# RWKV-type block on eight cores: spreading the prefix matrices by groups of eight chunks, and a back stage in two halves of the own steps

### What does this kernel compute?

```python
# block b: per batch and head (H = 16 heads of N = 8)
def step(wkv, x):
    d, a, knt, rk, vt, rt = x
    tmp = jnp.einsum('bhj,bhjk->bhk', a * knt, wkv)
    wkv = d[..., None] * wkv - knt[..., None] * tmp[:, :, None, :] + vt[..., None] * rk[:, :, None, :]
    return (wkv, jnp.einsum('bhij,bhj->bhi', wkv, rt))
wkv0 = jnp.zeros((B, H, N, N), queries.dtype)
_, out_t = jax.lax.scan(step, wkv0, xs)
out = jnp.swapaxes(out_t, 0, 1)
bonus = jnp.sum(rh * rkh, -1, keepdims=True) * 0.2 * vh * bonus_mult.reshape(1, 1, H, N)
out = (out + bonus).reshape(B, T, C)
mu = jnp.mean(out, -1, keepdims=True)
var = jnp.mean((out - mu) ** 2, -1, keepdims=True)
out = (out - mu) / jnp.sqrt(var + 1e-06) * ln_g + ln_b
out = out * gate
out = _mlp(out, oW1, ob1, oW2, ob2)      # C=128 -> 153 -> 128, exact gelu
```

### What does the change do?

Five things. (1) Each of the four spreads carries all eight columns of eight chunks instead of two columns of 32 chunks, in 8 matmuls of 64 columns instead of 2 of 256; spreads 0 and 2 serve the first set of links, 1 and 3 the second, and each link waits only for the spread that it reads. (2) The transpose of "onward" and that of "gathered" are two operations, and the spreads wait for the first alone. (3) The transpose of the hops' result is placed by the planner with the back stage. (4) The back stage from "y0" to the residual, and the layer norm's statistics ahead of the last pass, run in two halves of four own steps (128 tokens) each. The local output, scaled and with the bonus, is prepared ahead ("later_own"), and TensorE adds it in PSUM by a product with the identity. (5) The tables of the planner (durations, fillers, leads) are new, and so the order of instructions can differ on all engines.

```diff
-WARM = {"start": (10, None), ("in", 0): (5, None), ("wo",): (6, None), ("in", 1): (1, None), ("in", 2): (3, None), ("in", 3): (2, None),
-        ("mid_T", 0): (14, None), ("mid_T", 1): (25, None), ("gate", 0): (2, None), ("spread", 0): (5, None), ("blocks",): (59, None),
-        ("back",): (57, None), ("back_T",): (10, None), ("o_hid",): (4, None), ("o_out",): (1, None), ("ffn", 4): (8, None),
-        ("route", 4): (3, None)}
+WARM = {"start": (10, None), ("in", 0): (5, None), ("wo",): (6, None), ("in", 2): (10, None), ("k", 0): (4, None),
+        ("mid_T", 0): (14, None), ("mid_T", 1): (25, None), ("gate", 0): (2, None), ("tok_low", 3): (2, None), ("blocks",): (29, None),
+        ("back", 0): (38, None), ("back", 1): (10, None), ("back_T", 0): (2, None), ("o_hid", 0): (2, None), ("o_out", 0): (1, None),
+        ("o_out", 1): (1, None), ("ffn", 4): (9, None), ("route", 4): (3, None)}
...
-    op("dve", "turned", (2,), ("hop_copy", NC - 2), ("turned", 1))
+
+
+def spread_of(u, c):
+
+    return 2 * (c // GROUP) + u
 
 
 def plan_prefix_chain():
 
-    op("dve", "turned", (0,), ("cut",) + END_OF_PREFIX, gathered_by(*END_OF_PREFIX))
+    op("dve", "turned", (0,), ("cut",) + END_OF_PREFIX)
+    op("dve", "turned", (3,), gathered_by(*END_OF_PREFIX))
     for n in range(4):
         op("pe", "spread", (n,), ("turned", 0), ("picks",), takes=[(("spread", n), ("chain_in", n))])
         op("act", "chain_in", (n,), ("spread", n))
     for c in range(HALF):
         for u in (0, 1):
-            op("dve", "link_mul", (u, c), ("chain_in", 3), ("link", u, c - 1) if c else ("chain_start",))
+            op("dve", "link_mul", (u, c), ("chain_in", spread_of(u, c)) if c % GROUP == 0 else None, ("link", u, c - 1) if c else ("chain_start",), ("turned", 3), ("later_own",))
             op("dve", "link", (u, c), ("link_mul", u, c))
 
 
 def plan_back():
+    op("dve", "later_own", (), ("read", STEPS // READ - 1), ("bonus",), ("own_cum",))
+    op("dve", "turned", (2,), ("hop_copy", NC - 2), ("turned", 1))
...
     op("dve", "joined", (), ("onto_own",), ("turned", 2))
-    op("dve", "y0", (), ("joined",), ("read", STEPS // READ - 1))
-    op("dve", "through", (), ("y0",))
-    op("dve", "back_out", (), ("through",), ("bonus",), ("own_cum",))
     op("act", "gelu_table", (1,), ("stitch_copy",), ("own_gate",))
-    op("pe", "back_turn", (), ("back_out",), takes=[(("back",), ("back_norm", 0))])
-    turn("back", 0, ("back_turn",))
-    op("pe", "back_T", (0,), ("back_norm", 0), takes=[(("back_T",), ("back_z",))])
-    op("act", "back_z", (), ("back_T", 0))
-    op("dve", "gated", (), ("back_z",))
-    op("pe", "o_hid", (), ("gated",), takes=[(("o_hid",), ("o_gelu",))])
-    op("act", "o_gelu", (), ("o_hid",), ("gelu_table", 1))
-    op("act", "exp_table_2", (), ("o_gelu",))
+    for i in range(TILES):
+        op("dve", "y0", (i,), ("joined",), ("read", STEPS // READ - 1), ("through", i - 1) if i else None)
+        op("dve", "through", (i,), ("y0", i))
+        op("dve", "back_out", (i,), ("through", i), ("later_own",))
+        op("pe", "back_turn", (i,), ("back_out", i), takes=[(("back", i), ("back_norm", i))])
+        op("dve", "back_stats", (i,), ("back_turn", i))
+        op("pool", "back_rstd", (i,), ("back_stats", i))
+        op("dve", "back_norm", (i,), ("back_rstd", i))
+        op("pe", "back_T", (i,), ("back_norm", i), takes=[(("back_T", i), ("back_z", i))])
+        op("act", "back_z", (i,), ("back_T", i))
+        op("dve", "gated", (i,), ("back_z", i))
+        op("pe", "o_hid", (i,), ("gated", i), takes=[(("o_hid", i), ("o_gelu", i))])
+        op("act", "o_gelu", (i,), ("o_hid", i), ("gelu_table", 1))
+        op("pe", "o_out", (i,), ("o_gelu", i), takes=[(("o_out", i), ("back_add", i))])
+        op("dve", "back_add", (i,), ("o_out", i))
+    op("act", "exp_table_2", (), ("o_gelu", TILES - 1))
     op("act", "silu_table", (), ("exp", FFNS - 1))
-    op("pe", "o_out", (), ("o_gelu",), takes=[(("o_out",), ("back_add",))])
-    op("dve", "back_add", (), ("o_out",))

 def plan_all():
...
             def chain_in(n):
                 act.wait_ge(*done("spread", n))
-                act.activation(chain[:, :, :, 2 * n:2 * n + 2].rearrange("p c i j -> p j i c"),
-                               bank("spread", n)[:].rearrange("p (j i c) -> p j i c", j=2, i=N), ACT.Copy).then_inc(S["chain_in"], 1)
+                first = GROUP * (n // 2) + HALF * (n % 2)
+                act.activation(chain[:, first:first + GROUP, :, 0:N].rearrange("p c i j -> p j i c"),
+                               bank("spread", n)[:].rearrange("p (j i c) -> p j i c", j=N, i=N), ACT.Copy).then_inc(S["chain_in"], 1)
 
...
             def spread(n):
 
                 pe.wait_ge(*done("turned", 0))
                 pe.wait_ge(*done("picks"))
                 dst = take("spread", n)
-                mm(dst[:, 0:TOK], pick[:, 2 * n, :], fin_T)
-                mm(dst[:, TOK:2 * TOK], pick[:, 2 * n + 1, :], fin_T).then_inc(S["spread"], 1)
+                first = GROUP * (n // 2) + HALF * (n % 2)
+                for j in range(N):
+                    ins = mm(dst[:, N * GROUP * j:N * GROUP * (j + 1)], pick[:, j, :], fin_T.rearrange("p (i c) -> p i c", c=NC)[:, :, first:first + GROUP])
+                ins.then_inc(S["spread"], 1)
...
-            def back_turn():
-                pe.wait_ge(*done("back_out"))
-                dst = take("back")
-                for i in range(TILES):
-                    ins = pe.transpose(tile(dst, i), tile(o_ch, i), ident[:])
-                ins.then_inc(S["back_turn"], 1)
-
-            def o_hid():
-                pe.wait_ge(*done("gated"))
-                dst = take("o_hid")
-                mm(dst[:, 0:TOK], pack[:, OW1_AT:OW1_AT + P], o_lane[:])
-                mm(dst[0:ER, TOK:2 * TOK], pack[:, OW1_AT + P:OW1_AT + EH], o_lane[:]).then_inc(S["o_hid"], 1)
-
-            def o_out():
-                pe.wait_ge(*done("o_gelu"))
-                dst = take("o_out")
-                for i in range(TILES):
-                    mm(tile(dst, i), tile(hid[:, 1, :], i), w2(3), stop=False)
-                    ins = mm(tile(dst, i), tile(hid[0:97, 3, :], i), pack[0:97, O2R_AT:O2R_AT + C], start=False)
-                ins.then_inc(S["o_out"], 1)
+            def back_turn(i):
+
+                pe.wait_ge(*done("back_out", i))
+                dst = take("back", i)[:, 0:C]
+                pe.wait_ge(*done("later_own"))
+                mm(dst, tile(bonus, i), ident[:], stop=False)
+                mm(dst, tile(o_ch, i), ident[:], start=False).then_inc(S["back_turn"], 1)
+
+            def turn_back(i):
+                pe.wait_ge(*done("back_norm", i))
+                pe.transpose(take("back_T", i)[:, 0:P], normed["back"][:, 0, i, :], ident[:]).then_inc(S["back_T"], 1)
+
+            def o_hid(i):
+                pe.wait_ge(*done("gated", i))
+                dst = take("o_hid", i)
+                mm(dst[:, 0:P], pack[:, OW1_AT:OW1_AT + P], tile(o_lane, i))
+                mm(dst[0:ER, P:2 * P], pack[:, OW1_AT + P:OW1_AT + EH], tile(o_lane, i)).then_inc(S["o_hid"], 1)
+
+            def o_out(i):
+                pe.wait_ge(*done("o_gelu", i))
+                dst = take("o_out", i)[:, 0:C]
+                mm(dst, tile(hid[:, 1, :], i), w2(3), stop=False)
+                mm(dst, tile(hid[0:97, 3, :], i), pack[0:97, O2R_AT:O2R_AT + C], start=False).then_inc(S["o_out"], 1)
...
+                elif u == 0:
+                    dve.wait_ge(*done("cut", *END_OF_PREFIX))
+                    dve.transpose(fin_T, onward[:]).then_inc(S["turned"], 1)
                 else:
-                    dve.wait_ge(*done("cut", *END_OF_PREFIX))
                     dve.wait_ge(*done(*gathered_by(*END_OF_PREFIX)))
-                    step.inc(dve.transpose(fin_T, onward[:]))
-                    step.wait()
                     dve.transpose(chain[:, :, :, N].rearrange("p c i -> p i c"), gathered[:].rearrange("p (i k) -> p i k", i=N)).then_inc(S["turned"], 1)
...
             def link_mul(u, c):
+                if c % GROUP == 0:
+                    dve.wait_ge(*done("chain_in", spread_of(u, c)))
                 if c == 0:
-                    dve.wait_ge(*done("chain_in", 3))
-                    dve.wait_ge(*done("turned", 0))
+                    dve.wait_ge(*done("turned", 3))
                     dve.wait_ge(*done("chain_start"))
+                    dve.wait_ge(*done("later_own"))
                 else:
...
-            def first_read():
-
-                dve.wait_ge(*done("joined"))
+            def later_own():
 
                 dve.wait_ge(*done("read", STEPS // READ - 1))
-                for h in range(HL):
-                    r = own_reads[:, :, h * N:(h + 1) * N]
-                    step.inc(dve.tensor_tensor(big[:, h].rearrange("p (s j k) -> p s j k", s=STEPS, j=N),
-                                               w0[:, :, h * N:(h + 1) * N].unsqueeze(1).broadcast_to((P, STEPS, N, N)),
```

(130 more changed lines are left out.)

72 lines of the change are left out of this document (42 added, 30 removed), and 7 rows, old and new, of the table LEAD.

### Where does the old version spend its time?

How to read it: one execution, slowest core, us unless ns; L and a number is a source line. 1 busy time by engine, 2 the same in 40 slices (tenths; PEclk the granted TensorE clock), 3 DMA queues, 4 the chain that set the end, 5 groups by cost and what they waited for, 6 DMA issues and landing times. The chain is left out here.

```text
span 344.0 us, 6748 instructions; the slowest of 8 cores (341.0 to 344.0 us)
## 1 busy us (share of the span) xinstructions
PE 326.5 (95%) x2473; PEld 313.5 (91%) x2473; DVE 244.7 (71%) x630; ACT 153.0 (44%) x283; POOL 139.4 (41%) x199
## 2 busy tenths in 40 slices
PE   8898899999999999999999999979989999789996
PEld 8688799999999999999998999869989999589996
DVE  3688867444436999899999998968973978244433
ACT  0961326325579477953277534382114020352220
POOL 3296992000111376665343369976960000100000
PEclk9999899999999999999999999695558999999999
DMA  6995000000000000000000000000000000000000
GB/s 156 320 328 209 3 0 3 3 0 2 0 2 0 2 3 0 3 0 3 0 2 0 3 1 2 0 3 0 1 2 0 0 3 2 0 2 0 2 0 17
DMA packets 3776, 9.24 MB, mean 27 GB/s; under 512 B 672, under 2 KB 1312, under 8 KB 3616
## 3 DMA queue, kind: packets, MB, share of 16 engines
q1 hardware_dynamic: 3456, 8.54, 7.8%
q10 hardware_dynamic: 288, 0.28, 0.3%
HBM read 8.69 MB, written 0.13 MB: 26 GB/s over the span
## 5 line engine op out<-in xcount | busy, mean ns | idle before, releaser
L1258 PE MATMUL bank<-z_hi,w_lo 128*128 128x256 f32 x320 | 99.5, 311 | 0.7 <-DVE h_buf L1679 0.4
L1258 PE MATMUL bank<-z_lo,w_hi 128*128 128x256 f32 x320 | 90.5, 283 | 0.0
L1258 PE MATMUL bank<-z_hi,w_hi 128*128 128x256 f32 x320 | 90.3, 282 | 0.0
L1258 PE MATMUL bank<-w_down,h_buf 128*128 128x128 f32 x640 | 83.6, 275 | 0.0
L1110 ACT ACTIVATE s_buf<-bank 128x512 f32<-128x512 f32 x80 | 47.5, 598 | 81.0 <-PE bank L1258 80.3
L1679 DVE TENSOR_TENSOR h_buf<-s_buf,bank 128x512 f32<-128x512 f32 x80 | 54.6, 682 | 37.7 <-PE bank L1258 31.8
L1258 PEld LDWEIGHTS bank<-w_down,h_buf 128*128 128x128 f32 x640 | 77.7, 191 | 0.0
L1258 PEld LDWEIGHTS bank<-z_hi,w_lo 128*128 128x128 f32 x320 | 61.3, 192 | 1.7 <-issue 0.6
L1258 PEld LDWEIGHTS bank<-z_hi,w_hi 128*128 128x128 f32 x320 | 61.4, 192 | 0.3
L1258 PEld LDWEIGHTS bank<-z_lo,w_hi 128*128 128x128 f32 x320 | 60.8, 190 | 0.0
L1258 PE MATMUL bank<-ident 128*128 128x128 f32 x430 | 55.3, 290 | 1.6 <-POOL early L921 1.6
(11 more groups left out here) (239 smaller groups left out, 520.9 us busy)
## 6 DMA issues: line engine op xcount, KB each, us to landing
ring<-in_gate_up SPq DMA_DIRECT2D x4, 512.0 KB, 8.6
w_down<-in_down SPq DMA_DIRECT2D x8, 256.0 KB, 10.9
pack<-in_pack SPq DMA_DIRECT2D x1, 1164.5 KB, 17.8
lanes<-in_gate_up SPq DMA_DIRECT2D x2, 512.0 KB, 11.8
x<-in_x SPq DMA_DIRECT2D x4, 128.0 KB, 4.8
fields<-in_gate_up SPq DMA_DIRECT2D x1, 512.0 KB, 14.0
work<-in_gate_up SPq DMA_DIRECT2D x1, 512.0 KB, 15.8
keep<-in_mask SPq DMA_DIRECT2D x1, 384.0 KB, 18.0
```

The costliest lines, as they stand in the source:

```text
L1258: return pe.matmul(dst, lhs, rhs, start=start, stop=stop, **kw)
```

### What were the times without the change?

| | us |
|---|---|
| time, median of 3 runs | 345.4 (345.28 to 345.77) |
| the profiled execution: its own time | 346.05 |
| the profiled execution: span of its slowest core | 344.0 |
| spans of the eight cores | 341.0 to 344.0 |
| TensorE matmul busy | 326.5 (95%, fillers included) |
| VectorE busy | 244.7 (71%) |
| ScalarE busy | 153.0 (44%) |
| GpSimd busy | 139.4 (41%) |
| last prefix step ends | 254.75 |
| links run | 263.26 to 274.66 |
| back stage, from the joined state to the residual | 278.37 to 298.99 |
| last pass of the experts | 303.81 to 341.79 |

### What was predicted before the run?

The prediction took a dependent chain through VectorE, ScalarE and TensorE, from the prefix steps' end to the last FFN pass, as the bound. Gains of 1.5 + 0.4 + 3.0 = 4.9 us gave 340.5 us, range 337.8 to 343.5.

### Faster or slower?

Run time went up by 1.7%.

The changed kernel is slower. It took 350.86 us (median of 4 runs, 350.56 to 352.88), the kernel before 345.58 us on the same chip; the ratio is 1.0166 with a 95% interval of 1.0126 to 1.0205. The forecast was 340.5 us, faster. Comparisons leave out disturbed runs, so a ratio can differ a little from the quotient of the medians.

What follows compares the result with a forecast made beforehand.

Steps and rivals of the forecast that it cites:

- The links can start after one or two copies instead of four: Between spreads and links: one head set starts after one copy, the other after two, instead of all four; 1.5 us gained.
- Spreading begins 1 us earlier: After the prefix steps: spreads no longer wait for VectorE's second transpose, so they begin about 1 us earlier.
- The fillers as a wait: Ahead of the last pass: only fewer fillers leaving TensorE at half clock was named, ending near 347 us; slower 0.08.
- The back stage in halves gains nothing up to the end of the second half's output: Back stage: local and bonus additions (0.42 us) leave, the first half's small steps come in; no net gain to there.
- The tail behind it gains 3 us: From 290.16 to the FFN normalisation's end at 301.58: second-half instructions handle half the columns, GpSimd waits stay; 3 us gained.
- Moving the hops' transpose behind the prefix steps: At the end of the prefix steps: placing the transpose of the hops' result behind them gives perhaps 0.4 us.
- the preparation of the own outputs: On VectorE before the links: the new preparation, about 1.4 us, fits in the idle time.
- The regenerated order may cost: All engines before 225 us: the new order could cost more than the chain gives, ending near 347 us; slower 0.08.

### Why was the prediction wrong?

**The main cause.** The change writes the spreads of the prefix matrices as 64 TensorE passes of 64 columns, where there were 16 of 256. They took 13.75 us instead of 5.70 us, and everything that follows waits for them: with the new spreads alone, in the old order of instructions, the kernel took 350.07 us, 1.19% or about 4.1 us more than before. Two things make them slow, and each was seen; the first is the larger. A pass of 64 columns costs as much as one of 128: at the granted clock of 0.50 (1.2 GHz) one spread of 16 passes took 3.41 us, 0.213 us a pass, while with 8 passes of 128 columns for as many columns the copy could start 1.95 us after the spread did, instead of 3.55 us. And the clock stayed at 0.50 for all of the 64 narrow passes, though TensorE was busy in every microsecond of them; it had been there since about 232 us, through the hops, and rose to 1.00 only some 4 us into the fillers that follow. With passes of 256 columns it had risen within the spreads (0.50 to 260 us, 0.91 from 260 to 262), with 128 columns at 262.5. The sizes, as an estimate: passes of 256 columns were 0.427 us apart at half clock, so 16 of them at half clock throughout would take 6.8 us; from there to 13.75 us it is the number of passes, and only the 1.1 us from 5.70 to 6.8 is the clock that did not rise. With 128 columns in the changed kernel, and only the copies and waits of the spreads adapted to it, the time fell to 345.49 us, 0.9978 of the kernel before.

The Trainium skill says on the page "TensorE: Matmul & The Clock Gate", section "LDWEIGHTS (loading the stationary operand)", that the time to load the stationary operand goes with its number of columns. This case is in keeping with it: every pass has its own load of 128 columns, the 64 loads of the narrow spreads filled 13.79 us one behind the other, and the time of a pass stopped falling below 128 moving columns. No run here had fewer columns of weights, so that the load sets the floor is not shown.

**Point by point.**

1. The links can start after one or two copies instead of four, worth 1.5 us. This is the step that failed: the mechanism was there, but the time of the narrow passes in it was put far too low. Predicted were ends of the first two copies at 259.5 and at 261.5 to 262 us; measured were 263.01 and 266.41, and instead of a gain of 1.5 us the new spreads alone cost 4.1 us. With passes of 128 columns the step came true: from the first spread to the end of the links it took 16.1 to 16.6 us on the eight cores, before 18.2 to 19.0. The prediction named the risk (four times as many matmuls, narrower, a low clock) and then put no price on it; it took for the narrow spreads about the time of the wide ones. The price could have been worked out ahead from TensorE's timeline of the kernel before, in the stretch of the hops:

```profile
248.34 0.57 PE L1258 MATMUL bank<-work,ident 128*128 128x8 f32 x2
248.76 0.80 PE L1258 MATMUL bank<-slides,early 128*128 128x136 f32 x2
```

   Two passes of only 8 columns took 0.42 us (248.76 - 248.34) at half clock, 0.21 us each. The fillers of 128 columns there were 0.213 us apart as well (from 253.35 us on), so 64 passes of any width up to 128 take about 13.6 us, an estimate, unless the clock rises.
2. Spreading begins 1 us earlier. It did not. From the end of the last prefix step to the first spread it was 1.82 us, before 1.58. The second transpose is no longer waited for, but the hops, which stand ahead of the spreads on TensorE in both kernels, end later: before they were over at 253.15 us, 3.2 us ahead of the spreads; now the last but one ends only when the spreads start, at 258.37, and the very last comes behind them. Two hops take 3.35 us (copies on ScalarE at 253.53 and 256.88) where it was 2.61, because the new order runs two hops one behind the other and TensorE waits 0.37 us for the copy between them. The order allows this since the move of a hop's state now waits for the copy of the hop before instead of for the hop itself, an edit that the list of the change leaves out.
3. The fillers as a wait. The sum has nothing for them; the prediction named them only as possibly too few to keep the clock up. Behind the late spreads, 58 filler passes that began at half clock held TensorE until 281 us, with the blocks ready at 278.73: 2.2 us late. A delay of this kind is part of the 4.1 us of the new spreads alone.
4. The back stage in halves gains nothing up to the end of the second half's output. Right: from the joined state it took 11.94 us, before 11.79.
5. The tail behind it gains 3 us. The direction was right, the size was not: the tail shrank from 11.42 to 10.06 us, and with the back stage in halves alone the kernel took 344.76 us, 0.9964 of before, 1.2 us. The halves do stand in each other's way. Timelines of the changed kernel, VectorE, then TensorE, then ScalarE:

```profile
298.82 0.29 DVE L2038 SCALAR_TENSOR_TENSOR early_w<-hid,early_w 128x128 f32<-128x128 f32 x1 [0.97 <-ACT early_w L1266]
299.03 0.41 DVE L1600 TENSOR_SCALAR normed_front<-bank,moments_back,rstd_back 128x128 f32<-128x128 f32 x1
```

```profile
299.17 0.82 PE L1290 MATMUL bank<-early_w,pack 128*128 128x128 f32 x4 [0.49 <-DVE early_w L2038]
299.92 0.33 PE L1527 MATMUL bank<-ident,normed_front 128*128 128x128 f32 x1
```

```profile
300.43 0.36 ACT L1273 ACTIVATE hid<-bank,cols 25x128 f32<-25x128 f32 x1
300.69 0.44 ACT L1266 ACTIVATE early_w<-bank,halves 128x128 f32<-128x128 f32 x1
```

   The second half's normalisation (299.03) could have begun when its factor was there, at 298.52 (GpSimd, 297.94 + 0.58), but the first half's gate was ahead of it; its transpose waited from 299.44 to 299.92 for the first half's matmuls; its scaling waited from 300.25 to 300.69 for the first half's Gelu. That is 0.5 + 0.5 + 0.4 = 1.4 us of the 1.6 us that are missing.
6. Two small terms. Moving the hops' transpose behind the prefix steps was to give 0.4 us. No gain of it is seen: from the start of VectorE's instruction that writes "fields" (see 7) to the end of the last prefix step it took 23.1 us on four of the five cores without the collision of point 7 and 22.4 on the fifth, before 22.8 to 23.5. And the preparation of the own outputs was to fit in VectorE's idle time. The planner put it at 207.65 us, where VectorE is busy for 1.86 of 2 us, and not into the wait for the spreads; what that costs was not isolated.
7. The regenerated order may cost. The sum has nothing for it, but it was named, with the fillers, as the strongest way to a slower kernel, near 347 us, and it is the second cause. With the changed kernel's order, the old spreads and the old number of fillers, the kernel took 1.0048 of before, against 0.9964 for the back halves in the old order: about 2.9 us. Two places of it are seen in the traces. One is the hops of point 2. The other is a collision: VectorE's instruction that writes "fields" from "removal" and "cum" took 3.06 us on core 3 of the changed kernel instead of 0.42, as it ran beside GpSimd's expansion of 1,024 elements (231.70 to 234.54 us). It fell on 3 of the 8 cores in that execution, on 6 of 8 in the run with the changed order and old spreads, and on none of the kernel before. The cores of that run tell the two apart: from the start of this instruction to the first spread it took 26.6 us on the six cores with the collision, 25.55 us on the two without, and 24.4 to 25.1 us on every core of the kernel before. So the collision costs 1.1 us there, and the hops with the rest of the new order in this stretch 0.5 to 1.2 us. What is left of the 2.9 us was not placed.

The parts add up: 4.1 (spreads, with the fillers behind them) + 2.9 (order) - 1.2 (halves) = 5.8 us, and measured were 1.66% or 5.7 us. The intervals of the single parts are 0.9 us and more wide, so that they agree so closely is in part luck.

The Trainium skill names the collision on the page "GPSIMD Engine Reference", section "Specifications": GpSimd's way to SBUF is shared with VectorE, in contention with VectorE's instructions that have two SBUF inputs. The trace agrees, with 3.06 us against 0.42 us for an instruction with two such inputs.

### What carries over to other kernels?

Splitting a product so that its first part is ready sooner pays only while each piece is still wide enough: price it by the number of passes times the time of the shortest pass that the trace shows at the clock of that stretch, not by its columns. Where the clock is low when the pieces start, don't count on it to rise: here it rose within the spreads with pieces of 128 and 256 columns, and not with 64. The idea itself paid once the pieces were 128 columns wide. And fillers sized for one schedule become a wait or a gap in another, so look at what stands behind them on TensorE after every change of the stretch ahead.

### What did the runs show of the hardware that was not expected?

- The granted clock stayed at 0.50 through 13.7 us in which TensorE was busy without a gap by the profile's count, as long as the passes had 64 columns; in the same place it rose within the spreads with 128 and with 256 columns. Ten filler passes of 128 columns just ahead of the narrow ones (252.88 to 255.36 us) did not change that.
- A pass of 64 columns and one of 128 cost the same at half clock, 0.213 us; passes of 8 columns were no cheaper.
- One VectorE instruction took 0.42 or 3.06 us depending on which side of GpSimd's instruction it started, and which of the two differed from core to core in one execution. On core 1 of the changed kernel it started 0.01 us ahead of GpSimd's and took 0.425 us; GpSimd's then took 3.15 us instead of 2.85. Further on the collision is worth 1.1 us.
- In the changed order the cores of one execution part ways ahead of this instruction as well. In the run with the changed order, the old spreads and 59 fillers, the granted clock was at 0.50 for 6.8 us, from about 216 to 223 us, on four cores and stayed at 1.00 there on the other four; the instruction started at 231.7 to 233.4 us on the first and at 228.1 to 228.4 on the others. In the kernel before, all eight cores had such a stretch. So a comparison of single cores across two kernels can mislead by more than 3 us, and the time goes by the core that has both the low clock and the collision: core 2 here, with the longest span.
